# Two-branch attention with a mixture of experts: later key stacks, interleaved query stacks, one ScalarE copy per projected chunk

## The edit

The key stacks of the second branch's head h are sent behind the rows of unit 12 + h instead of unit 10 + h. The query stacks of head h follow the load of one of eight weight pieces each instead of standing behind all eight. Of each projected chunk ScalarE makes only the full-precision copy `qk_f`; the high part is copied from it by GpSimd, which then subtracts as before.

```diff
--- before.py
+++ after.py
@@ -256,12 +256,12 @@
                                  ).then_inc(res_loaded, 16)
                 if n + 3 < H:
                     first_keys(n + 3)
-                h = n - OCH * H + H - 2
+                h = n - OCH * H + BATCH
                 if 0 <= h < H:
 
                     sp.wait_ge(parts_ready, 2 * QK_CHUNKS)
 
-                    sp.wait_ge(act_full, ACT_AT["score", step_of(n - 2, NT - 1)] + 1)
+                    sp.wait_ge(act_full, ACT_AT["score", step_of(OCH * H - H + h, NT - 1)] + 1)
                     for half in (1, 0):
                         stack_keys(sp, h, half)
             for i in range(2):
@@ -479,23 +479,14 @@
                 act.wait_ge(act_full, ACT_AT[job] + 1)
                 return p_act[ACT_AT[job] % SCORES]
 
-            def high_qk(bank, branch, i):
-
-                x, c = QK_ORDER[i]
-                bias = bqk[:, branch, "qk".index(x):"qk".index(x) + 1]
-                return bias, nc.scalar.activation(part_of[x][0][:, c * C:(c + 1) * C], bank[:, :], ACT.Identity, bias=bias)
+            bias_of = lambda branch, x: bqk[:, branch, "qk".index(x):"qk".index(x) + 1]
 
             def take_qk(branch, i):
-                if i == 0:
-
-                    for h in range(H):
-                        wait_stacked(act, h, branch)
-                else:
+                if i:
 
                     act.wait_ge(parts_ready, branch * QK_CHUNKS + i)
-                bank = full(("qk", branch, i))
-                bias, _ = high_qk(bank, branch, i)
-                nc.scalar.activation(qk_f[:, :], bank[:, :], ACT.Identity, bias=bias).then_inc(act_read, 1)
+                nc.scalar.activation(qk_f[:, :], full(("qk", branch, i))[:, :], ACT.Identity,
+                                     bias=bias_of(branch, QK_ORDER[i][0])).then_inc(act_read, 1)
 
             def take_sums(b):
                 if b:
@@ -540,8 +531,11 @@
             act.wait_ge(bias_loaded, 16 * H)
             for i in range(QK_CHUNKS):
 
+                x, c = QK_ORDER[i]
+
                 act.wait_ge(qk_made, i + 1)
-                high_qk(p_act[i % SCORES], 0, i)[1].then_inc(hi_made, 1)
+                nc.scalar.activation(part_of[x][0][:, c * C:(c + 1) * C], p_act[i % SCORES][:, :], ACT.Identity,
+                                     bias=bias_of(0, x)).then_inc(hi_made, 1)
 
             for job in RUN_IN:
                 if job[0] in jobs:
@@ -710,7 +704,15 @@
                 x, c = QK_ORDER[i]
                 cols = slice(c * C, (c + 1) * C)
 
+                if i == 0:
+
+                    for h in range(H):
+                        wait_stacked(pool, h, 1)
+
                 pool.wait_ge(act_read, ACT_AT["qk", 1, i] + 1)
+                nc.gpsimd.tensor_copy(part_of[x][0][:, cols], qk_f[:, :]).then_inc(hi_made, 1)
+
+                pool.wait_ge(hi_made, QK_CHUNKS + i + 1)
                 nc.gpsimd.tensor_tensor(part_of[x][1][:, cols], qk_f[:, :], part_of[x][0][:, cols].bitcast(F32), ALU.subtract
                                         ).then_inc(parts_ready, 1)
 
@@ -766,6 +768,9 @@
                 load_ff(k)
             for k, (_, dst, at) in enumerate(ff_pieces):
 
+                pool.wait_ge(act_full, ACT_AT["score", step_of(OCH * H - H + k, NT - 1)] + 1)
+                stack_queries(pool, k, later_queries[k])
+
                 cols = slice(at, at + FF_STAGE)
 
                 pool.wait_ge(ff_loaded[k % 2], 16 * (k // 2 + 1))
@@ -778,11 +783,6 @@
 
                     pool.wait_ge(ff_lo, k + 1)
                     load_ff(k + 2)
-
-            for h in range(H):
-
-                pool.wait_ge(act_full, ACT_AT["score", step_of(OCH * H - H + h, NT - 1)] + 1)
-                stack_queries(pool, h, later_queries[h])
 
             pool.wait_ge(power_set, 1)
             pool.wait_ge(z_var_ready, 1)
```

## The program it belongs to

```python
xh = x[:, :, :DH]                                   # x: (4, 2048, 256), DH = 128, 8 heads of 16
x1 = layernorm(xh + mha(xh, wq1, bq1, wk1, bk1, wv1, bv1, wo1, bo1), g1, be1)
xs = holt(x, ALPHA, BETA)                           # exponential smoothing along the sequence
xsh = xs[:, :, :DH]
x2 = layernorm(xsh + mha(xsh, wq2, bq2, wk2, bk2, wv2, bv2, wo2, bo2), g2, be2)
y = concatenate([x1, x2], axis=-1)
y_ff = relu(y @ w_ff1.T + b_ff1) @ w_ff2.T + b_ff2
x = _layernorm(x + layernorm(y + y_ff, g_ff, be_ff))
# then 16 routed experts (top 4) and a shared one, and a last layernorm
# mha: q, k, v = x @ w.T + b per head; softmax(q k^T / 4) v; then @ wo.T + bo
```

## The kernel as it stood

| what | value |
|---|---|
| median of 3 runs | 677.43 us (676.26 to 679.2) |
| the profiled execution | 676.39 us |
| its span, slowest core (core 3) | 674.6 us |
| spans of the eight cores | 664.3 to 674.6 us |
| PE, DVE, ACT, POOL busy | 93%, 73%, 57%, 24% of the span |
| last scores of the attention stage begin at | 430.8 us |

### Its profile

One profiled execution on the slowest core, in us unless ns is written; L12 is line 12 of the kernel. 1 busy time (PEld: TensorE's weight loads), 2 busy tenths in 40 slices (PEclk: granted clock), 3 DMA queues, 4 the chain that ended last, 5 costly groups with the idle time before them and its releaser, 6 DMA issues. The chain is left out here.

```text
span 674.6 us, 10000 instructions; the slowest of 8 cores (664.3 to 674.6 us)
## 1 busy us (share of the span) xinstructions
PE 627.7 (93%) x3606; PEld 352.4 (52%) x3606; DVE 495.4 (73%) x665; ACT 387.1 (57%) x732; POOL 165.1 (24%) x202
## 2 busy tenths in 40 slices
PE   7999999999969999999999999899897898999995
PEld 3653333434423334333333333388886787788884
DVE  4568888877858897989978987277886859654444
ACT  3006887787747887878878878567442242222221
POOL 3995100010178430000000000220203523233330
PEclk9857999999979999999999999999898979999999
DMA  7554110000245321000000000192004231123210
GB/s 191 153 140 112 41 32 1 2 1 1 55 96 141 96 91 26 2 1 1 2 1 2 1 1 1 63 303 89 0 6 106 44 52 47 64 65 93 64 32 31
DMA packets 39864, 38.00 MB, mean 56 GB/s; under 512 B 24310, under 2 KB 28424, under 8 KB 39784
## 3 DMA queue, kind: packets, MB, share of 16 engines
q1 hardware_dynamic: 35544, 28.17, 16.0%
q0 software_dynamic: 4016, 9.19, 4.8%
q10 hardware_dynamic: 256, 0.00, 0.0%
HBM read 23.51 MB, written 1.11 MB: 37 GB/s over the span
## 5 line engine op out<-in xcount | busy, mean ns | idle before, releaser
L578 DVE TENSOR_REDUCE max_part<-p_pair 128x1 f32<-128x1024 f32 x256 | 305.1, 1220 | 65.9 <-PE p_pair L318 64.4
L555 ACT ACTIVATE prob<-p_score 128x512 f32<-128x512 f32 x512 | 270.7, 603 | 83.0 <-PE p_score L334 82.7
L318 PE MATMUL p_pair<-k_rows,q_rows 63*128 63x512 f32 x512 | 204.5, 475 | 11.4 <-DMA q_rows<-q_rows 5.3
L334 PE MATMUL p_score<-q_rows,k_rows 64*128 64x512 f32 x512 | 208.2, 464 | 1.6 <-ACT prob L555 1.6
L318 PEld LDWEIGHTS p_pair<-k_rows,q_rows 63*128 63x128 f32 x512 | 87.8, 193 | 182.1 <-ACT prob L555 129.9
L350 PE MATMUL p_av<-prob,v_ones 128*32 128x512 f32 x1024 | 138.1, 611 | 2.5 <-ACT prob L555 0.7
L334 PEld LDWEIGHTS p_score<-q_rows,k_rows 64*128 64x128 f32 x512 | 90.1, 187 | 14.9 <-ACT prob L555 11.5
L1346 DVE TENSOR_TENSOR act_lo<-gated,act_hi 128x512 fp32r<-128x512 f32 x52 | 51.2, 984 | 48.5 <-ACT act_hi L1235 48.1
L1250 ACT ACTIVATE gated<-p_unit 128x512 f32<-128x512 f32 x36 | 21.6, 599 | 107.8 <-PE p_unit L1045 85.4
L1627 POOL TENSOR_TENSOR gated<-gated,cw_all 128x512 f32<-128x512 f32 x32 | 44.9, 1404 | 112.7 <-ACT gated L1250 79.2
L1043 PE MATMUL p_unit<-h_feat,w_experts_high 128*128 128x512 f32 x144 | 58.8, 409 | 6.1 <-DVE gated L1338 6.0
(11 more groups left out here) (186 smaller groups left out, 697.3 us busy)
## 6 DMA issues: line engine op xcount, KB each, us to landing
cw_all<-cw_kept SPq DMA_DIRECT2D x32, 256.0 KB, 3.2
w_raw<-in_experts SPq DMA_DIRECT2D x17, 384.0 KB, 11.6
k_rows<-k_part SPq DMA_DIRECT2D x96, 64.0 KB, 2.3
q_rows<-y_feat POOLq DMA_DIRECT2D x96, 64.0 KB, 2.3
q_rows<-max_neg SPq DMA_DIRECT2D x128, 0.5 KB, 2.1
ff_raw<-in_ff POOLq DMA_DIRECT2D x8, 256.0 KB, 4.2
x_feat<-in_x_feat SPq DMA_DIRECT2D x4, 256.0 KB, 6.7
x_in<-in_x_own SPq DMA_DIRECT2D x2, 512.0 KB, 5.5
```

What stands on the lines that cost most here:

```text
L318: done = nc.tensor.matmul(banks[:, kc, :], qs[row:row + MAX_ROW, h, q0:q0 + T], ks[row:row + MAX_ROW, h, kc * C:(kc + 1) * C], start=True, ...
L334: nc.tensor.matmul(bank[:, :], ks[row:row + SIDE, h, key:key + T], qs[row:row + SIDE, h, c * C:(c + 1) * C], start=True, stop=True).then_i ...
L555: nc.scalar.activation(prob[k // QUAD % 2][:, k % QUAD, :], bank[:, :], ACT.Exp, scale=1.0 / DK ** 0.5).then_inc(act_read, 1)
L578: nc.vector.reduce_max(mpart[n % 2][:, t, half:half + 1], pair, AX.X).then_inc(dve_read, 1)
```

## Expected

In the first attention stage TensorE was taken as nearly always busy, ScalarE close behind, with one large hole. 5.3 + 2 + 2.5 made about 10 us on this core; less a little for other cores, 668.5 us, range 664.5 to 673.

## Measured

Run time went down by 0.86%.

Over eight runs beside the kernel before, the changed kernel takes 672.13 us at the median (before: 677.89 us). The ratio is 0.9914, with a 95% interval of 0.9888 to 0.9941: it is faster, by 5.8 us, between 4.0 and 7.6. The profiled execution took 667.94 us and its slowest core 666.1 us, against 676.39 and 674.6 before.

A forecast was written before the change was run, and what follows sets the result against it.

The forecast's parts named there:

- The main cause: First attention stage, unit 11: key stacks ahead in SyncE's program, waiting for the last chunk, send its rows 6.8 us late.
- TensorE's wait for the row: Before unit 11 TensorE stands 5.32 us until the row copy lands; moving the key stacks saves the 5.3 us.
- The low clock behind the wait: Behind the hole, 190 to 200 us, 8.1 us of busy PE at 0.66 clock; 2 us taken back.
- The second ScalarE copy of each of six projected chunks: One ScalarE instruction fewer per chunk, about 0.6 us each, half to all on the path: 2 to 3.5 us, 2.5 summed.
- The query stacks between the weight pieces: Spreading query stacks among weight pieces moves work TensorE doesn't wait for: gain nothing.
- From the core to the chip: About 10 us on the profiled core; a little taken off, as another core may then be the last.
- The strongest way to the other side: From unit 12, rows sharing DMA land about 1 us late each over eight units: 681 us; chance of slower 0.03.

## Looking back

### Why the prediction was right where it was, and what it mis-sized

The prediction, 668.5 us (664.5 to 673) and faster with a chance of 0.87, holds for the direction and the range: 672.1 us were measured, 0.9 us inside the upper end. It forecast 8.9 us of gain from 677.4 and 5.8 came, 4.0 to 7.6 by the interval. Its cause was right; one term of its sum, 2.5 us, was worth nothing.

**The main cause.** The attention stage is a sequence of 32 units, one for each branch, chunk of queries and head. Before a unit TensorE needs one row of negated maxima, which SyncE brings in by four transfers and a copy. SyncE executes its waits in program order. Before, the key stacks (transfers that lay out the keys of the second branch's first head) stood ahead of the row of unit 11, and waited for the last projected chunk. TensorE stood 2.8 to 6.7 us on every core for that row, and went on at a low clock. With the key stacks moved two units later alone the kernel took 0.9889 of the time (0.9821 to 0.9956) and the wait was gone on every core; with all the rest of the change but not this, 1.0013 (0.9983 to 1.0042) and the wait was there. With the whole change and that row held back by a wait of SyncE alone, wait and cost came back (1.0029 of the time, 0.9994 to 1.0064). ScalarE copies each unit's outputs to `o_raw`; from the copy of unit 9 to that of unit 10 the median of the cores fell from 18.1 us to 10.6 us. On core 3, before, SyncE waited for GpSimd's split of the last chunk, which ended at 178.16 + 1.28 = 179.44. The row of the split in the timeline, and the row of SyncE's wait in the table of waits (total, times, longest, in us):

```profile
178.16 1.28 POOL L714 TENSOR_TENSOR k_part<-qk_f,k_part 128x512 fp32r<-128x512 f32 x1 [12.32 <-ACT qk_f L498]
...
SPq L186 <- POOL k_part L714: 11.4, 1, 11.4
```

The maxima were ready at 176.34, the first stack was issued at 179.47 and the row at 183.14: 3.1 us of the delay were SyncE's wait for the chunk, 3.7 the six issues behind it.

**TensorE's wait for the row, 5.3 us on core 3, all of it saved: right.** It went in full, on every core.

**The low clock behind the wait, 2 us: right, as far as a remainder shows it.** On core 3, where the profile before was read, the interval between the two `o_raw` copies fell by 7.3 us, from 17.95 to 10.63 us on core 7 of the kernel after; less the wait of 5.3 that leaves 2.0. No run here has the wait without the fall of the clock, so the two were not measured apart. Windows of the kernel before, core 3, over the end of the hole and behind it (busy PE, PEld, DVE, ACT, POOL, then the granted clock):

```profile
189.00:192.00 3.00, 0.10 (x1) 0.13 (x2) 0.00 (x0) 0.00 (x0) 1.08 (x3) 0.78 0.60 145
192.00:194.00 2.00, 2.00 (x10) 1.25 (x14) 1.26 (x2) 0.87 (x2) 1.62 (x3) 0.50 0.49 180
194.00:196.00 2.00, 2.00 (x10) 0.34 (x12) 1.26 (x2) 0.70 (x2) 1.91 (x3) 0.50 0.40 74
196.00:198.00 2.00, 2.00 (x12) 1.02 (x16) 1.00 (x1) 1.42 (x3) 1.03 (x2) 0.62 0.32 59
198.00:200.00 2.00, 2.00 (x15) 0.70 (x8) 1.78 (x3) 1.79 (x5) 1.34 (x2) 1.00 0.45 131
```

The clock falls while TensorE stands and is at 0.50, the lower of its two levels (1.2 and 2.4 GHz), for over 4 us after work has come back. The same eight matmuls take 1.94 us there and 1.06 us once it has risen:

```profile
193.88 1.94 PE L350 MATMUL p_av<-prob,v_ones 128*32 128x512 f32 x8
...
197.81 1.06 PE L350 MATMUL p_av<-prob,v_ones 128*32 128x512 f32 x8
```

The Trainium skill, in "TensorE: Matmul & The Clock Gate", Part 1 on the HAM clock gate, says that the gate has these two states, 1.2 and 2.4 GHz, and is set by how busy the array has been recently. The 0.50 and 1.00 rows agree (the values between are means over a change of the clock), and so does this: over the eight cores of all six kernels profiled, between 90 and 420 us the clock fell once during or within 1.6 us after each of the 25 waits for that row or the next, and nowhere else.

**The second ScalarE copy of each of six projected chunks, 2.5 us: mis-sized, it was worth nothing.** The prediction took half to all of six times 0.6 us as lying on the path, since ScalarE runs close behind TensorE in this stage. With one copy per chunk but the key stacks where they had been, the intervals with a projection in them took what they had taken (11.7 to 15.6 us, the same within 0.02 us but for the one with the hole), and with the key stacks moved alone, both copies in place, they were those of the whole change. ScalarE after the projection of the last chunk, before the change (core 3); ahead of these rows stand its two copies at 176.82 and 177.41:

```profile
177.97 1.24 ACT L555 ACTIVATE prob<-p_score 128x512 f32<-128x512 f32 x2
179.12 0.59 ACT L515 ACTIVATE o_raw<-p_av 128x512 f32<-128x512 f32 x1
179.59 1.58 ACT L555 ACTIVATE prob<-p_score 128x512 f32<-128x512 f32 x3
```

and after it (core 7), behind its only copy at 176.28:

```profile
176.86 0.59 ACT L549 ACTIVATE prob<-p_score 128x512 f32<-128x512 f32 x1
178.07 0.60 ACT L549 ACTIVATE prob<-p_score 128x512 f32<-128x512 f32 x1 [0.62 <-PE p_score L334]
178.56 0.59 ACT L506 ACTIVATE o_raw<-p_av 128x512 f32<-128x512 f32 x1
179.04 1.58 ACT L549 ACTIVATE prob<-p_score 128x512 f32<-128x512 f32 x3
```

The `o_raw` copy starts 3.52 us after the projection's first matmul (175.60) before, and 3.51 us after it (175.05) now. In between TensorE has work of its own, the projection of 1.12 us and the weighing of four tiles, 1.07 us, and ScalarE has room for both copies. Before it ran its two exponentials back to back; now it waits 0.62 us for TensorE between them. The time of the copy turned into idle time. A sign of it was in the trace before: ScalarE idles 0.52 us ahead of its first copy, waiting for TensorE.

**The query stacks between the weight pieces, nothing: right for the time.** With them and the single copy but without the later key stacks the ratio is 1.0013. Whether they cost the transfers beside them something is open: in that kernel 6.9 to 8.2 us passed from sending the row of unit 11 to the issue of its copy, where 4.4 to 6.3 had passed.

**From the core to the chip.** Wait and clock together are 7.3 us on core 3, and 6.8 us in the mean of the eight attention stages. The spans, as the mean of all cores over 17 and 7 executions, which were not run side by side, fell from 671.3 to 665.2 us, 6.1 with a standard error of 0.6; the median of the slowest core, which is the metric, fell by 5.8. The rest is within the spread. Outside the stage the time differs from execution to execution: over all cores profiled the first `o_raw` copy starts anywhere from 62.0 to 73.7 us. The gain might also have been given back later, as the profiled execution after the change had more falls of the clock behind attention (43 against 24 us, summed over eight cores as the time lost to them); with the row of unit 11 held back and the wait in place they cost 44 us, so nothing points to its removal as their cause.

**The strongest way to the other side**, rows of unit 12 and later landing too late among key stacks, query stacks and weight pieces, to end at 681 us, didn't come: no core waited for a row copy between 150 and 240 us after the change. But it was close. On core 1 of the kernel after, the copy of unit 12 was issued at 191.86 and landed 3.6 us later, at 195.47; TensorE's first instruction of unit 12, a weight load (PEld), stands 0.1 us behind it, and 0.54 us behind the last weight load of the unit before for the same tile (195.03):

```profile
195.57 0.18 PEld L318 LDWEIGHTS p_pair<-k_rows,q_rows 63*128 63x128 f32 x1 [0.36 <-issue]
```

On core 7 0.11 us pass between these two loads at unit 11 (185.53 and 185.64), where the copy had landed at 184.52. So core 1 had nothing to spare, and its interval there is 10.69 us instead of 10.62. And a wait was seen once: with the key stacks one unit later alone, one core of eight waited 1.7 us for the row of unit 12. With nothing left on one core, that none waited longer with the whole change is in part luck.

### What to carry to other kernels

On a queue engine that serves two purposes, look for an issue that is ready and stands behind one that still waits: compare when its data were finished with when it was issued. Here 6.8 us lay between them and a swap in program order gave the whole gain, while moving and sparing work beside it gave nothing. Before a term for an instruction saved is put into a sum, see whether its engine idles for the bottleneck within the same step; where it did here, the time saved joined that idle time. After moving transfers, look at how long before its use each of the others lands: here one core had nothing left. And judge a change of 1% on a chip with eight cores by the stage of every core, not by the slowest core of a single profile.

### What the runs showed of the hardware

The cost of TensorE's wait is larger than the wait itself. The wait for a row of maxima, and by how much the interval between `o_raw` copies over it was longer than 10.63 us, what it takes without a wait:

| kernel, core | wait, us | interval longer by, us | beyond the wait, us |
|---|---|---|---|
| key stacks one unit later, core 4 | 1.74 | 2.66 | 0.92 |
| before, core 5 | 2.84 | 3.61 | 0.77 |
| before, core 1 | 3.04 | 4.55 | 1.51 |
| before, core 6 | 4.26 | 5.76 | 1.50 |
| before, core 3 | 5.32 | 7.33 | 2.01 |
| before, core 7 | 6.31 | 8.33 | 2.02 |
| unit 11's row held back, core 3 | 9.38 | 11.37 | 1.99 |

In all 21 waits of 5.3 us and more in these kernels it was 1.7 to 2.0 us beyond the wait.

Even a wait of 1.7 us was followed by a stretch at the lower level, on core 4 of the kernel with the key stacks one unit later (columns: length of the window, then busy PE, PEld, DVE, ACT and POOL, granted clock, DMA share, GB/s):

```profile
198.00:200.00 2.00, 0.41 (x2) 0.09 (x2) 0.41 (x1) 0.60 (x1) 0.66 (x2) 1.00 0.52 112
200.00:202.00 2.00, 1.85 (x14) 0.88 (x14) 1.31 (x3) 1.11 (x3) 1.78 (x2) 0.88 0.60 207
202.00:204.00 2.00, 2.00 (x14) 0.83 (x6) 1.21 (x2) 0.73 (x2) 1.75 (x3) 0.50 0.36 119
204.00:206.00 2.00, 1.58 (x14) 0.23 (x10) 1.22 (x1) 1.80 (x4) 1.27 (x2) 0.76 0.56 79
```

The clock is still at full in the window that holds the wait, and at 0.50 in 202 to 204, when TensorE is busy throughout. Waits of a few microseconds so cost 1.3 to 1.5 times their length in this stage, and one of 9.4 us 1.2 times.
